# Linear attention with the time mix in the weights, 32-row keys and head norms on 16 values a token

**Profile.** The page is one execution under the profiler, slowest core; times in us unless marked ns, Lnnn a source line. Parts: engine busy times, 40 slices in busy tenths (PEclk is TensorE's granted clock), DMA queues, the critical chain, the costliest instruction groups (busy, mean ns, idle before and its releaser), DMA issues.

```text
span 819.6 us, 19469 instructions
## 1 busy us (share of the span) xinstructions
PE 705.4 (86%) x5804; PEld 612.4 (75%) x5805; DVE 556.1 (68%) x1731; ACT 404.3 (49%) x858; POOL 304.6 (37%) x340
## 2 busy tenths in 40 slices
PE   1624989989999987999989897689998999999992
PEld 0514989989999974666656675456698999999992
DVE  3687668584333767888799998989587565333464
ACT  3554675633333333646557675267456653333330
POOL 2053743767733347100000000374016726753332
PEclk9999999999999998999999999699999999999997
DMA  9913767678887943000000000012267768887895
GB/s 312 402 43 110 227 207 217 178 232 247 264 255 227 307 136 103 1 2 0 1 0 2 1 2 1 24 50 91 63 188 212 244 201 249 261 261 236 265 324 173
DMA packets 120675, 129.47 MB, mean 158 GB/s; under 512 B 33552, under 2 KB 76688, under 8 KB 120464
## 3 DMA queue, kind: packets, MB, share of 16 engines
q1 hardware_dynamic: 99408, 103.62, 41.7%
q0 software_dynamic: 8704, 17.97, 6.0%
q10 hardware_dynamic: 12480, 6.87, 2.9%
HBM read 98.77 MB, written 29.64 MB: 157 GB/s over the span
## 4 chain that ended last, share of the span: by engine, by line
PE 44%; DVE 21%; issue 12%; POOL 7%; ACT 7%; DMA 5%; SPq 2%; ACTq 0%; DVEq 0%; POOLq 0%
PE bank L1638 16%; PE bank L1653 9%; PE bank L1671 7%; POOL y_rows L600 4%; DVE shared L1365 4%; POOL slot_rows L584 3%; PE bank L1704 2%; DVE mix L1435 2%; DVE yroot L1372 2%; DMA back<-slot_rows 1%; PE bank L1562 1%; DMA y_rows<-ys,back 1%; PE bank L1762 1%; PE bank L1626 1%; DVE bn L915 1%
## 5 line engine op out<-in xcount | busy, mean ns | idle before, releaser
L1638 PE MATMUL bank<-xsT,wst 128*128 128x128 f32 x2304 | 282.2, 276 | 0.0
L1638 PEld LDWEIGHTS bank<-xsT,wst 128*128 128x128 f32 x2304 | 270.6, 193 | 0.0
L600 POOL DMA_INDIRECT y_rows<-ys,back x144 | 141.1, 980 | 170.8 <-DVE ys L1268 147.2
L1254 DVE TENSOR_TENSOR shared<-shared,bank 128x512 f32<-128x512 f32 x144 | 98.8, 686 | 138.7 <-PE bank L1638 120.3
L1653 PE MATMUL bank<-wd,shared 128*128 x1152 | 153.2, 276 | 8.4 <-DVE ys L1268 8.1
L744 ACT ACTIVATE xsT<-bank,cols 128x128 f32<-128x128 f32 x144 | 65.7, 456 | 175.3 <-PE bank L1626 172.6
L1653 PEld LDWEIGHTS bank<-wd,shared 128*128 128x128 f32 x1152 | 140.1, 192 | 10.2 <-issue 10.1
L584 POOL DMA_INDIRECT slot_rows<-n,slot x128 | 128.8, 1006 | 40.4 <-issue 30.5
L1671 PE MATMUL bank<-rx,kz 128*128 128x512 f32 x256 | 124.0, 608 | 1.0 <-ACT rx L847 1.0
L751 ACT ACTIVATE shared<-bank 128x512 f32<-128x512 f32 x144 | 85.9, 597 | 54.6 <-PE bank L1638 52.7
L570 POOL COPY n<-ids 128x4 int32<-128x4 int32 (+1 forms) x28 | 5.8, 206 | 286.8 <-DVE slot L1148 217.3
(11 more groups left out here) (186 smaller groups left out, 935.9 us busy)
## 6 DMA issues: line engine op xcount, KB each, us to landing
wst<-in_wg SPq DMA_DIRECT2D x144, 256.0 KB
wst<-in_wu SPq DMA_DIRECT2D x144, 256.0 KB
slot_rows<-Y SPq DMA_DIRECT2D x18, 520.0 KB, 9.5
xs<-slot_rows SPq DMA_DIRECT2D x144, 64.0 KB
Y<-y_rows ACTq DMA_DIRECT2D x22, 256.0 KB, 5.5
Y<-y_rows SPq DMA_DIRECT2D x10, 256.0 KB, 4.0
back<-slot_rows SPq DMA_DIRECT2D x144, 1.0 KB
y_rows<-ys,back POOLq DMA_INDIRECT x144
```

What stands on the lines that cost most here:

```text
L600: pool.indirect_dma_start(y_rows, bass.IndirectOffsetOnAxis(back[:, n, 1:2].bitcast(I32), 0), ys[:, n % RING, :], None).then_inc(s_back[(b ...
L1254: dve.tensor_tensor(hidT[:, k2, :], sg[:, k2, :], bank[3 + k2][:], ALU.mult).then_inc(s_hid, 1)
L1638: mm = pe.matmul(bank[1 + 2 * m + k2][:, c * P:(c + 1) * P], wst[:, w4, m, c * P:(c + 1) * P], xsT[:, k2, :], start=True, stop=True)
```

**Old kernel.**

| | before |
|---|---|
| median of 3 runs | 822.7 us (820.13 to 823.95) |
| profiled execution: its time, span | 821.37 us, 819.6 us |
| mean granted TensorE clock | 0.976 |
| busy PE, PEld | 705.4 us (86%), 612.4 us (75%) |
| busy DVE, ACT, POOL | 556.1 us (68%), 404.3 us (49%), 304.6 us (37%) |
| chain that ended last | PE 44%, DVE 21%, issue 12%, POOL 7%, ACT 7%, DMA 5% |

**Computes.**

```python
xx = jnp.pad(x, ((0, 0), (1, 0), (0, 0)))[:, :-1]      # the token before
xr = x * time_mix_r + xx * (1 - time_mix_r)            # the same for k, v, g
r, k, v = heads(xr @ W_r.T), heads(xk @ W_k.T), heads(xv @ W_v.T)
g = silu(xg @ W_g.T)
def step(s, chunk):                                    # over 16 chunks of a sequence
    rr, kk, vv = chunk
    att = einsum('bhik,bhjk->bhij', rr, kk) * w_mat    # decay and causal mask by head
    out = att @ vv + einsum('bhik,bhkv->bhiv', rr, s) * wb
    return ws * s + einsum('bhjk,bhjv->bhkv', kk * wk, vv), out
y = out / 8
y = (y - y.mean(-1)) / sqrt(y.var(-1) + EPS)           # over the 8 channels of a head
return (y * ln_w + ln_b) * g @ W_o.T
```

**Patch.** The time mix moves into the weights: `now` is W scaled by the mix, `ago` the rest, and a projection is two accumulated products, of the row and of the row before it. W_v is divided by 8 and centred over each head's channels once, so the outputs come out centred. The keys are one tile `kT` in place of four zero-padded ones, and a score product contracts over the quad's 32 partitions alone; a decay multiply takes two banks. The keys in rows are a transpose of `kT`, no second projection. The variance of a head is one value (16 a token), its root is inverted in that form, copied out to 128 channels and transposed by TensorE. The rows are normalised and transposed two steps ahead; the loop is written out from step -2, and the groups of the next layer's front end, spread over three steps, and the routing sit on other steps.

```diff
-STATS = {6: 0, 8: 1, 10: 2, 12: 3}
-FRONT = {7: (2, 0), 8: (2, 1), 9: (2, 2), 10: (2, 3), 13: (3, 0), 14: (3, 1)}
-FRONT_END = {n + 1: front for n, front in FRONT.items()}
-ROUTE = {11: 4}
+STATS = {5: 0, 7: 1, 9: 2, 11: 3}
+FRONT = {4: (2, 0), 6: (2, 1), 8: (2, 2), 9: (2, 3), 11: (3, 0), 13: (3, 1)}
+ROUTE = {12: 4}
...
-def attention_steps(eng, step):
-    steps(eng, -1, ((2, 6),), NA + 1, 2, lambda n, p, near: step(n, p))
+def attention_steps(step):
+    for n in range(-2, NA + 1):
+        step(n, n % 2)
...
+def fronts_at(n):
+    return [group_no(FRONT[n - age]) if n - age in FRONT else None for age in range(3)]
...
-        kz = sb("kz", [P, 2, QUADS, AT])
+        kT = sb("kT", [P, 2, AT])
...
-            pool.memset(kz[:], 0.0).then_inc(s_kz, 1)
...
+            def mix_weights():
+                act.wait_ge(s_fold, 1)
+                for i, m in enumerate("rkvg"):
+                    ins = act.activation(now[:, i, :], weight(m), ACT.Copy, scale=col("mix_" + m))
+                ins.then_inc(s_now, 1)
...
                     if close:
-                        act.wait_ge(s_cen, n)
-                        if not known(n) or n >= 2:
-                            act.wait_ge(s_z, n - 1)
-                        act.activation(yc[:], bank[4][:, AT:2 * AT], ACT.Copy)
-                        act.activation(sq[:], bank[4][:, AT:2 * AT], ACT.Square).then_inc(s_sq, 1)
-                        if known(n) and n == NA:
-                            tile_rows(1, 0, 0)
-                        act.wait_ge(s_yvar, n)
-                        act.activation(yroot[:], bank[4][:, 0:AT], ACT.Sqrt, bias=const("eps")).then_inc(s_yroot, 1)
-                    if front is not None and early(n):
-                        roots(front)
-                    if prep:
-                        act.wait_ge(s_xnp, n + 2)
-                        if known(n) and n == -1:
-                            act.activation(xT[:, q, 0:1], consts[:, 0:1], ACT.Copy, scale=0.0)
-                        else:
-                            act.wait_ge(s_XT, n + 1)
-                            act.activation(xT[:, q, 0:1], xT[:, p, AT:AT + 1], ACT.Copy,
-                                           scale=0.0 if known(n) and n == NQ - 1 else 1.0)
-                        act.activation(xT[:, q, 1:AT + 1], bank[6][:, 0:AT], ACT.Copy).then_inc(s_XT, 1)
-                    if known(n) and n == NA:
-                        tile_silu(1, 0, 0)
+                        act.wait_ge(s_av, 2 * n)
+                        if n >= 2:
+                            act.wait_ge(s_yvar, n - 1)
+                        act.activation(sq[:], bank[4][:, 0:AT], ACT.Square).then_inc(s_sq, 1)
+                        if n >= 2:
+                            act.wait_ge(s_yn, n - 1)
+                        act.activation(yl[:], bank[4][:, 0:AT], ACT.Copy, scale=col("ln_w")).then_inc(s_y8, 1)
...
+                        act.activation(yroot[:], bank[7][:, AT:AT + AG * HEADS], ACT.Sqrt, bias=const("eps")
+                                       ).then_inc(s_yroot, 1)
...
                         act.wait_ge(s_rkp, n + 2)
-                        if not known(n) or n >= 0:
-                            act.wait_ge(s_rx, n + 1)
+                        if n >= 0:
                             act.wait_ge(s_rw, n + 1)
-                        act.activation(rT[:], bank[7][:, 0:AT].rearrange("p (a t) -> p a t", a=AG), ACT.Copy)
-                        for i in range(QUADS):
-                            own = slice(32 * i, 32 * i + 32)
-                            ins = act.activation(kz[own, q, i, :], bank[7][own, AT:2 * AT], ACT.Copy)
-                        ins.then_inc(s_rk, 1)
-                    if front is not None and early(n):
-                        n1_out(front, bank[5], n2T)
-                    if prep:
+                        act.activation(kT[:, q], bank[6][:, AT:2 * AT], ACT.Copy)
+                        act.activation(rT[:], bank[6][:, 0:AT].rearrange("p (a t) -> p a t", a=AG), ACT.Copy
+                                       ).then_inc(s_rk, 1)
                         act.wait_ge(s_rk, n + 2)
                         for l in range(HQ):
                             ins = act.activation(rx[:, q, :, l, :], rT[:], ACT.Copy, scale=const("heads4")[:, l:l + 1])
                         ins.then_inc(s_rx, 1)
...
-                    if not known(n) or 0 <= n < NA:
-                        act.wait_ge(s_av, n * 2 + 2)
-                        act.activation(yT[:], bank[4][:, 0:AT], ACT.Copy, scale=1.0 / HD).then_inc(s_y8, 1)
...
+            def centre_values():
+                by_head = weight("v").rearrange("p (h d) -> p h d", d=HD)
+                link.wait()
+                link.step(dve.tensor_scalar(weight("v"), weight("v"), 1.0 / HD, None, ALU.mult))
+                link.wait()
+                link.step(dve.tensor_reduce(v_sum[:], by_head, AX, ALU.add))
+                link.wait()
+                dve.scalar_tensor_tensor(by_head, v_sum[:].unsqueeze(2).broadcast_to([P, HEADS, HD]), -1.0 / HD, by_head,
+                                         ALU.mult, ALU.add).then_inc(s_fold, 1)
+            def mixed_rest():
+                dve.wait_ge(s_now, 1)
+                dve.wait_ge(s_fold, 1)
+                at = WEIGHTS.index("r")
+                dve.tensor_tensor(ago[:], weights[:, at:at + 4, :], now[:], ALU.subtract).then_inc(s_fold, 1)
...
                 def mask(n, c):
-                    if not known(n) or n >= 1:
-                        dve.wait_ge(s_av, n * 2 + (c - 1))
-                    for q in range(4):
-                        dve.wait_ge(s_sc, n * 8 + (4 * c + q + 1))
-                        dve.tensor_tensor(att[:, c, 4 * q:4 * q + 4, :],
-                                          bank[q][:].rearrange("p (h i) -> p h i", i=P),
-                                          wm[:, 4 * q:4 * q + 4, :], ALU.mult).then_inc(s_att, 1)
-                def group_norm(n, q):
-                    dve.wait_ge(s_yroot, n)
-                    dve.reciprocal(yroot[:], yroot[:]).then_inc(s_yrstd, 1)
-                    dve.wait_ge(s_yrstd, n)
-                    dve.scalar_tensor_tensor(yn[:], yc[:], col("ln_w"), yroot[:], ALU.mult, ALU.mult).then_inc(s_yn, 1)
-                    dve.wait_ge(s_yn, n)
-                    dve.wait_ge(s_vg, n)
-                    if not known(n) or n >= 2:
-                        dve.wait_ge(s_o, n - 1)
-                    dve.scalar_tensor_tensor(zT[:], yn[:], col("ln_b"), gT[:, q], ALU.add, ALU.mult).then_inc(s_z, 1)
+                    if n >= 1:
+                        dve.wait_ge(s_av, 2 * n + c - 1)
+                    for h in range(2):
+                        dve.wait_ge(s_sc, 4 * n + 2 * c + h + 1)
+                        own = slice(h * HEADS // 2, (h + 1) * HEADS // 2)
+                        dve.tensor_tensor(att[:, c, own, :],
+                                          score_banks[:, h * 1024:(h + 1) * 1024].rearrange("p (h i) -> p h i", i=P),
+                                          wm[:, own, :], ALU.mult).then_inc(s_att, 1)
...
+                def group_norm(n, q):
+                    dve.wait_ge(s_spread, n)
+                    dve.wait_ge(s_y8, n)
+                    dve.tensor_tensor(yn[:], yl[:], bank[7][:, AT:2 * AT], ALU.mult).then_inc(s_yn, 1)
+                    dve.wait_ge(s_yn, n)
+                    dve.wait_ge(s_vg, n)
+                    if n >= 2:
+                        dve.wait_ge(s_o, n - 1)
+                    dve.scalar_tensor_tensor(zT[:], yn[:], col("ln_b"), gT[:, q], ALU.add, ALU.mult).then_inc(s_z, 1)
...
-                    if prep:
-                        dve.wait_ge(s_XT, n + 2)
-                        dve.tensor_tensor(delta[:], xT[:, q, 1:AT + 1], xT[:, q, 0:AT], ALU.subtract).then_inc(s_delta, 1)
-                        dve.wait_ge(s_delta, n + 2)
-                        if not known(n) or n >= 0:
-                            dve.wait_ge(s_kp, n + 1)
-                        for i, m in enumerate("rkvg"):
-                            ins = dve.scalar_tensor_tensor(mix[:, i, :], delta[:], col("mix_" + m), xT[:, q, 0:AT],
-                                                           ALU.mult, ALU.add)
-                        ins.then_inc(s_mix, 1)
...
+                    if close:
+                        dve.wait_ge(s_yroot, n)
+                        dve.reciprocal(head_rstd[:], yroot[:]).then_inc(s_hrstd, 1)
+                        dve.wait_ge(s_hrstd, n)
+                        dve.tensor_copy(yrstd[:].rearrange("p a (h d) -> p (a h) d", d=HD),
+                                        head_rstd[:].unsqueeze(2).broadcast_to([P, AG * HEADS, HD])).then_inc(s_yrstd, 1)
+                    if front_mid is not None:
+                        add_proj(front_mid // G, front_mid % G, bank[5])
+                    if front is not None:
+                        dve.wait_ge(s_xa, rows_ready(front // G, front % G))
...
+                    if close:
```

(165 more changed lines are left out.)

215 lines of the change are left out of this document (79 added, 136 removed).

**Forecast.** The prediction took TensorE and VectorE together to bound the attention stage. Sixteen steps at 2.5 us less gave 40 us, with the expert stages keeping their time: 783 us, range 763 to 814 us.

**After the run.** The edit saved 4.8% of the run time.

The kernel takes 782.73 us in the median of four runs (776.22 to 786.47), where the kernel before took 822.6 us: a ratio of 0.9518, with a 95% interval from 0.9475 to 0.9561, 39.9 us less. The profiled execution is the fastest of the four, 776.22 us with a span of 774.4 us, so a comparison of the two traces comes to 45.2 us (spans of 819.6 and 774.4 us).

A forecast was written before the change was run, and what follows sets the result against it.

The forecast's parts named there:

- the plain step: Attention step without layer-norm groups: 14.83 us before, forecast at about 12.3 us.
- TensorE and VectorE together as the bound: Attention stage, sixteen steps: PE busy 19.3 of 20 us in plain steps, VectorE 19.2 in steps with layer-norm groups.
- 3 to 3.5 us a step off VectorE: VectorE in attention: mixes, subtraction and wide reciprocal go, about 0.7 us comes; net 3 to 3.5 us a step.
- 3.9 us a step off the scores: TensorE's sixteen score instructions, about 7.8 us a step: if pairs of row bands overlap, 3.9 us go.
- the doubled projections, the variance and the spreading: Work added to TensorE's attention steps, giving back about 2 us; TensorE net about 2.3 us less.
- the remaining loop: Attention step order stays a loop through both engines: score, mask, output, state, norm, score.
- VectorE's waits: In the attention loop, the spread of head roots goes through PE and back: VectorE waits about 2.5 us a step.
- The mean gain: Attention steps, plain and with norm groups: about 2.5 us less each, over sixteen steps.
- a few us: Layer two's first scatter starts one step later, in a shorter stage, and may give back a few us.
- the 40 us forecast: Attention's sixteen steps: 16 x 2.5 = 40 us less.
- The forecast way to a loss: Attention: row bands do not overlap, scores keep 7.8 us, doubled projections add 1.5 us a step: about 847 us; slower 0.09.

**Why the prediction was right.**

The main cause of the 40 us is that two limits of a step fell together: TensorE's list of products, and the loop in which TensorE and VectorE wait for each other. The changed kernel took 782.7 us, the kernel before 822.6 (821.1 and 822.8 beside the runs named below). Taking either part out of the changed kernel gave most or all of the gain back: with its score products over all 128 rows of the keys, and not in bands of 32 rows, it took 815.9 us, and with VectorE's old mixes and wide reciprocal put back on spare tiles 823.5 us. The 32-row products alone, put into the kernel before, took 827.7 us. The other limit then held the plain step: TensorE's unbroken list, with 128-row scores and doubled projections, at 15.4 us, or the loop with VectorE's old work at 13.9 to 14.0 us. With both parts the loop runs in 11.4 us, for 14.8 before.

Two things stay open. In the kernel before, other products stand between the pairs of score products, so only two bands overlapped there, and some steps ran at half the clock; the 827.7 us are not all that the bands could do there. And the new places of the next layer's groups and the loop written out were never run alone. They were in both runs of the changed kernel that lost the gain, so they don't make it by themselves; what they add to it is not shown.

- The prediction named TensorE and VectorE together as the bound. This is shown by the two runs in which one part was taken out; putting 3.8 us a step of VectorE work back, ahead of the spreading that VectorE waits for, cost 40.8 us, the whole gain; in another place it may cost less.
- It took 3 to 3.5 us a step off VectorE. The traces show 3.8 us gone and 0.64 us come, a 32-value reciprocal (0.35 us) and a copy (0.29 us): 3.2 us net, as estimated.
- It took 3.9 us a step off the scores, by pairs of bands. That size was wrong: all four bands overlap when their products stand in a row, eight instructions in 1.14 us where eight over 128 rows took 3.60 us, about 5 us a step. The Trainium skill, TensorEngine Tiling (Array Packing), section Theoretical Speedup, gives "Up to 4×" for a dimension of at most 32; the trace agrees, with a factor of 3.2.
- It charged TensorE 2 us a step for the doubled projections, the variance and the spreading. The work is there, but little of it lies on the loop: without the second products, 1.7 us a step, a plain step fell by 0.2 us and fifteen steps of the trace by 3.5 us. The median fell by 7 us, and where the rest of that lies is open.
- It described the remaining loop (score, mask, output, state, norm) and put VectorE's waits in it at 2.5 us a step; they are 0.88 + 1.78 = 2.66 us. It put the plain step at 12.3 us, and it is 11.42. The mean gain was put at 2.5 us a step and is 2.9 (46.4 us in sixteen).
- It left "a few us" to be given back by the scatter into the last expert block, and did not put them into its sum. They were 6.8 us: the first expert product starts 9.1 us after the attention's last outputs, where it was 2.3. Holding that scatter back by 22.8 us moved that product by 22.5 us and the kernel by 18.8.

That the number was met within 0.3 us is luck. In the trace the steps gained 6 us more than the 40 us forecast, the entry gave 7 us back, and the stretches ahead of the steps and behind the entry, which the sum had at nothing, were 5.5 us shorter: 45.2 us in all. The traced execution is the fastest of four that span 10 us, and their median is 39.9 us below the kernel before. The forecast way to a loss, bands that do not overlap and 847 us, would have been no loss either: with 128-row scores in their place the kernel took 815.9 us, as the plain step grew by 0.6 us over the kernel before and not by 1.5, and the attention as a whole took 279.7 us for 284.4.

**What to carry to other kernels.**

Where two engines alternate in a loop, work out both limits of the step, the unbroken list of each engine and the loop through both; a change to one may measure as nothing until the other is made, so parts that fail alone should be tried together. Here the kernel took 815.9, 823.5 or 827.7 us with one part only and 782.7 with both. Put the products of disjoint row bands (here 32 of the 128 partitions each) next to each other: eight instructions in a row, over four bands, took 1.14 us, and four in a row, over two bands, took 1.13. And look at what was ready early before: a stage that gets 48 us shorter can run into a producer, here a scatter of 40 us on GpSimd, whose last part had started 25 us ahead of the stage's end and now starts with it.

**What the runs showed of the hardware.**

VectorE was slowed while GpSimd worked on SBUF. In the kernel before, four mixes took 2.94 us and two row normalisations 2.71 us while GpSimd scaled and added tiles of X and H; without GpSimd the same took 1.67 and 0.59 us:

```profile
321.21 2.94 DVE L1435 SCALAR_TENSOR_TENSOR mix<-delta,cols,xT 128x256 f32<-128x256 f32 x4
322.61 1.26 POOL L612 TENSOR_TENSOR X<-X,H 128x512 f32<-128x512 f32 x1
...
329.52 2.71 DVE L1347 TENSOR_SCALAR xn<-X,amv,arstd 128x128 f32<-128x128 f32 x2
329.53 1.27 POOL L615 TENSOR_TENSOR X<-X,Y 128x512 f32<-128x512 f32 x1
...
358.64 0.59 DVE L1347 TENSOR_SCALAR xn<-X,amv,arstd 128x128 f32 x2
...
364.79 1.67 DVE L1435 SCALAR_TENSOR_TENSOR mix<-delta,cols,xT 128x256 f32<-128x256 f32 x4
```

The multiply by `w_until`, which reads one operand from PSUM, took 0.42 us beside GpSimd and 0.41 without it. The Trainium skill, SBUF — State Buffer, section Who interferes with whom, says that a VectorE instruction with two SBUF inputs contends with a GpSimd instruction that reads SBUF; the trace agrees for the mixes.

TensorE came to half its clock (1.2 of 2.4 GHz) after it had idled. With the compact keys alone it was busy for 2.19 of the 4 us from 420 us and for 2.08 of the 4 us from 544 us; from 424 to 432 us and from 548 to 556 us it was then granted 0.50, and the steps there were 2 to 4 us longer than before. How much of that the clock made is not shown.

The mean granted clock of a whole execution tells little of its time. In 25 executions the kernel before had means from 0.936 to 0.980, and took 817.8 us at 0.940, 818.3 at 0.976, 824.1 at 0.939 and 823.9 at 0.979.
